# Causal filters on sixteen 32x32 tiles of TensorE, zero rows under short products, and another order of the steps

## What was changed

The four filters become one step. The values lie as 32 channels of each block by four shifts, dealt so that every 32 partitions hold 8 channels with their four shifts, and each 32x32 tile of weights applies four taps of all four filters to those 8 channels (zero weights where a filter has no more taps). Sixteen tiles cover the array, and eight rounds do what 1 + 2 + 4 + 8 rounds did; the four row blocks write four banks. The outputs of a bank are then 8 channels of each of four filters, so the router's weights are loaded in that order by 16 transfers, and the weighted sum adds strided pieces of 8. The zeroing of the edges becomes one product by a column of zeros and ones. The bias product, formerly four of 12 rows and 128 columns, is one of 128 rows and 512 columns; the expert-share product has 128 rows instead of 27, the rest zero. A setup step `s_w` is new, and `ORDER` is another one throughout (its lines are cut here).

```diff
--- before.py
+++ after.py
@@ -30,105 +30,118 @@
 NP = NH * GB
 FIRS = (3, 7, 15, 31)
 FIR_GROUPS = [(f, kg) for f, k in enumerate(FIRS) for kg in range((k + 3) // 4)]
+NKG = 8
 BIG = 1.0e30
 
 
 
 
 ORDER = """
-a_y/0 s_a a_ga/0 a_s0/0 a_y/1 a_km/0 a_kt/0 a_ga/1 a_err/0 a_km/1 a_s0/1 a_kt/1 a_dots/0 a_y/2 a_s0/2 a_y/3 a_c/0
...
+a_y/0 s_a a_ga/0 a_s0/0 a_km/0 s_m a_y/1 a_kt/0 a_err/0 a_s0/1 a_ga/1 a_km/1 a_dots/0 a_y/2 a_kt/1 s_x a_err/1 a_c/0
...
@@ -155,6 +168,7 @@
     ("s_g3", 0): [("wme", ("s_g3", 0)), ("bme", ("s_g3", 0)), ("biases", ("s_g3", 0))],
     ("s_g4", 0): [("rows", ("s_g4", 0))],
     ("s_b1", 0): [("taps", ("s_b1", 0))],
+    ("s_w", 0): [("s", ("s_w", 0))],
     ("a_c", 0): [("u", ("a_c", 0))], ("a_out", 0): [("y", ("a_out", 0))],
     ("x_sc", 0): [("s", ("x_ex", 0))], ("x_pv", 0): [("s", ("x_na", 0))], ("c_sc", 0): [("s", ("c_ex", 0))], ("c_pv", 0): [("s", ("c_na", 0))],
     ("c_ft", 0): [("s", ("c_fa", 0))], ("f_cnt", 0): [("s", ("f_cnt", 0))],
@@ -164,7 +178,7 @@
     ("g_d", 0): [("s", ("g_e0", 0))], ("g_d", 4): [("s", ("g_e1", 0))], ("g_d", 6): [("s", ("g_e3", 0))],
     ("g_b4", 0): [("s", ("g_b5", 0))], ("g_b7", 0): [("s", ("g_e2", 0))],
 }
-for _name in ("b_kk", "b_at"):
+for _name in ("b_kk", "b_at", "b_fir"):
     BANKS[_name, 0] = [(f"h{_k}", (_name, 0)) for _k in range(NH)]
 for _k in range(6):
     BANKS["f_hid", _k] = [("gate", ("f_hid", _k)), ("up", ("f_hid", _k))]
@@ -351,7 +367,7 @@
     for i_ in range(NA):
         tile, sol = sb(f"small{i_}", [P, 940]), sb(f"sol_t{i_}", [P, 160])
         taken = sb(f"taken{i_}", [P, GB, NE], BF16)
-        idx, idx2, top = sb(f"idx{i_}", [P, GB, 8], U32), sb(f"idx2{i_}", [P, GB, 8], U32), sb(f"top{i_}", [P, GB, 27], BF16)[:, :, :]
+        idx, idx2, top = sb(f"idx{i_}", [P, GB, 8], U32), sb(f"idx2{i_}", [P, GB, 8], U32), sb(f"top{i_}", [P, GB, P], BF16)[:, :, :]
         for g_, own, first in ((i_, 0, 40), (i_ + NA, 800, 844)):
             v_ = carve(tile, own, st=(GB, 6), mv=(GB, 2), r=(GB,), nm=(GB,))
             v_.update(carve(tile, first, sbar=(GB,), xbar=(GB,), sq=(GB,), kmdk=(2 * GB,), vec=(3, GB), err=(GB,),
@@ -441,13 +457,13 @@
             a = g % NA
             vsh = slot(g, 8, 4).rearrange("p (c m) -> p c m", c=4)
             kept = dram["xt"][g].rearrange("q (h m) -> (q h) m", h=2)
+            by_row = kept.rearrange("(c u) m -> u c m", c=4)
             o.wait_ge(sem("v_made"), g + 1)
             upper_half(o, g)
             e.dma_start(kept, slot(g, 5)).then_inc(sem(f"v_out{a}"), 16)
             o.wait_ge(sem(f"v_out{a}"), 16 * (g // NA + 1))
             for s in range(4):
-                e.dma_start(vsh[32 * s:32 * s + 32, :, s:],
-                            kept.rearrange("(c p) m -> p c m", c=4)[:, :, 0:GT - s]).then_inc(sem(f"shifted{a}"), 16)
+                e.dma_start(vsh[s:P:4, :, s:], by_row[:, :, 0:GT - s]).then_inc(sem(f"shifted{a}"), 16)
 
         def b_ag(g, k):
             a = g % NA
@@ -525,8 +541,15 @@
         for p_ in ("once_rows", "once_l1"):
             load(p_)
         a_load(EARLY[1], 0)
-        for p_ in ("l1a", "l0f"):
-            load(p_)
+        rw1 = cols["l1a"]["rw1"][0]
+        load("l1a", 0, rw1 + 256)
+        load("l1a", rw1 + 5 * 256)
+        for c in range(4):
+            for f in range(4):
+                src = dram["l1a"][32 * c:32 * c + 32, rw1 + (1 + f) * 256:rw1 + (2 + f) * 256].rearrange("(r u) m -> u r m", r=4)
+                dst = wt("l1a", "rw1", 256, 1024).rearrange("p (r m) -> p r m", r=4)
+                e.dma_start(dst[32 * c + 8 * f:32 * c + 8 * f + 8], src).then_inc(sem("ld_l1a"), 16)
+        load("l0f")
         for g in EARLY:
             c_load(g)
         for p_ in ("l1x", "l1f"):
@@ -628,9 +651,7 @@
 
 
             got("s_g4", -1, "rows")
-            for b in range(GB):
-                e.matmul(f.ap[:, part(b)], bias_pick[0:12, i:i + 1].to_broadcast([12, P]), bias_parts[0:12, :],
-                         start=b == 0, stop=False)
+            e.matmul(b4(f.ap), bias_pick[:, i:i + 1].to_broadcast([P, P]), rep_b(bias_parts[:, :]), start=True, stop=False)
 
         def s_b1(g, k):
             landed(o, "const", "once_rows")
@@ -642,6 +663,12 @@
             m.then_inc(f.filled, 1)
 
 
+        def s_w(g, k):
+            landed(o, "const", "once_l1")
+            f = begin("s_w", g)
+            o.wait_ge(sem("rows_by_shift"), 1)
+            e.matmul(f.ap[:, 0:4 * nfg], t_["rows_by_shift"], wt("once_l1", "fir"), start=True, stop=True).then_inc(f.filled, 1)
+
         def a_y(g, k):
             landed(o, "l0a")
             o.wait_ge(*loaded("xF_in", g))
@@ -844,13 +871,13 @@
             o.wait_ge(sem("thirds_made"), g + 1)
             f = begin("f_gw", g)
             for b in range(GB):
-                m = e.transpose(f.ap.bitcast(BF16)[0:27, part(b)], small[g]["top"][:, b, :], identb[:, :])
+                m = e.transpose(f.ap.bitcast(BF16)[:, part(b)], small[g]["top"][:, b, :], identb[:, :])
             m.then_inc(f.filled, 1)
 
         def f_e(g, k):
             got("f_gw", g)
             f = begin("f_e", g, "s", k)
-            e.matmul(f.ap, expert[0:27, part(k)], expert_shares[g % 2], start=True, stop=True).then_inc(f.filled, 1)
+            e.matmul(f.ap, expert[:, part(k)], expert_shares[g % 2], start=True, stop=True).then_inc(f.filled, 1)
 
         def f_d(g, k):
             got("f_e", g, "s", k)
@@ -909,17 +936,17 @@
 
         def b_fir(g, k):
             o.wait_ge(made, MADE["s_b2"])
-            o.wait_ge(sem("edge_zeroed"), 3 * g + 3)
-            o.wait_ge(sem(f"shifted{g % NA}"), 64 * (g // NA + 1))
-            f = begin("b_fir", g, "s", k)
+            o.wait_ge(sem("edge_zeroed"), g + 1)
+            heads_f = [begin("b_fir", g, f"h{r}") for r in range(4)]
             vsh = slot(g, 8, 4).rearrange("p (c b t) -> p c b t", c=4, b=GB)
-            kgs = [kg for ff, kg in FIR_GROUPS if ff == k]
-            for n, kg in enumerate(kgs):
-                for c in range(4):
-                    col = FIR_GROUPS.index((k, kg)) * 4 + c
-                    m = e.matmul(b4(f.ap)[32 * c:32 * c + 32, :, 4 * kg:], firw[:, col, :],
-                                 vsh[:, c, :, 0:P - 4 * kg], start=n == 0, stop=n == len(kgs) - 1)
-            m.then_inc(f.filled, 1)
+            for kg in range(NKG):
+                for r in range(4):
+                    r_ = slice(32 * r, 32 * r + 32)
+                    for c in range(4):
+                        m = e.matmul(b4(heads_f[r].ap)[32 * c:32 * c + 32, :, 4 * kg:], firw[r_, kg, c, :],
+                                     vsh[r_, c, :, 0:P - 4 * kg], start=kg == 0, stop=kg == NKG - 1)
+                    if kg == NKG - 1:
+                        m.then_inc(heads_f[r].filled, 1)
 
         def by_head(step, g, i):
 
@@ -1010,7 +1037,7 @@
             e.transpose(f.ap[:, 0:P], slot(g, 15)[:, 0:P], ident).then_inc(f.filled, 1)
 
         def b_mx(g, k):
-            got("b_fir", g, "s", k)
+            got("b_fir", g, f"h{k}")
             turn(begin("b_mx", g, "s", k), slot(g, 3 + k))
 
         def b_nF(g, k):
@@ -1219,9 +1246,29 @@
             e.tensor_copy(flat(taps[:, 1:3, :]), f.ap[:, 0:8]).then_inc(f.emptied, 1)
             e.tensor_copy(taps[:, 0, :], wt("l1a", "q_taps")).then_inc(made, 1)
 
+        def s_w(g, k):
+            landed(o, "const", "once_l1")
+            e.tensor_copy(t_["rows_by_shift"].rearrange("p (u s) -> p u s", s=4),
+                          ident.rearrange("p (s u) -> p u s", s=4)).then_inc(sem("rows_by_shift"), 1)
+            f = full("s_w", g)
+            e.tensor_copy(flat(taps_by_row[:, :, :]), f.ap[:, 0:4 * nfg]).then_inc(f.emptied, 1)
+            e.tensor_reduce(eye8[:, :], wt("once_l1", "eye32").rearrange("p (u s) -> p u s", s=4), AX, ALU.add)
+            e.tensor_reduce(shift_col[:, :], ident.rearrange("p (u s) -> p s u", s=4), AX, ALU.add).then_inc(*o.link())
+            o.settle()
+            for j in range(1, 3):
+                e.tensor_tensor(shift_col[:, j:j + 1], shift_col[:, j:j + 1], shift_col[:, j - 1:j], ALU.add).then_inc(*o.link())
+                o.settle()
+
         def s_b2(g, k):
-            e.tensor_tensor(firw[:, :, :], wt("once_l1", "fir").unsqueeze(2).to_broadcast([P, nfg * 4, CH]),
-                            wt("once_l1", "eye32").unsqueeze(1).to_broadcast([P, nfg * 4, CH]), ALU.mult)
+            f = fill("s_w", g)
+            got(f)
+            o.settle()
+            e.memset(firw[:, :, :, :], 0.0).then_inc(*o.link())
+            o.settle()
+            for n, k_ in enumerate(FIRS):
+                first, kgs = FIR_GROUPS.index((n, 0)), (k_ + 3) // 4
+                e.tensor_tensor(firw[:, 0:kgs, :, 8 * n:8 * n + 8], taps_by_row[:, first:first + kgs, :].unsqueeze(3).to_broadcast([P, kgs, 4, 8]),
+                                eye8[:, :].unsqueeze(1).unsqueeze(2).to_broadcast([P, kgs, 4, 8]), ALU.mult)
             landed(o, "const", "l1a")
             e.memset(sides[:, :], 0.0).then_inc(*o.link())
```

(128 more changed lines are left out.)

138 lines of the change are left out of this document (40 added, 98 removed).

## What the kernel has to compute

```python
x = _layernorm(x + L0_attn(x));  x = _layernorm(x + L0_xattn(x, ctx));  x = _layernorm(x + L0_ffn(x))
x = _layernorm(x + L1_attn(x));  x = _layernorm(x + L1_xattn(x, ctx));  x = _layernorm(x + L1_ffn(x))
...
def _fir(x, filt):            # L1_attn: causal, one filter per channel (4 heads x 32)
    b, l, h, d = x.shape
    xc = x.transpose(0, 2, 3, 1).reshape(b, h * d, l)
    y = _causal_dw_conv(xc, filt.reshape(h * d, -1))
    return y.reshape(b, h, d, l).transpose(0, 3, 1, 2)
...
paths = [_fir(v_direct, f) for f in (fir_w3, fir_w7, fir_w15, fir_w31)] + [delta_out]
...
router_in = jnp.concatenate([hidden_states] + [p.reshape(B, L, H * DV) for p in paths], axis=-1)
hmid = jax.nn.gelu(router_in @ router_W1 + router_b1, approximate=False)
...
ctx = sum((probs[..., i:i + 1] * paths[i] for i in range(5)))
o = context_mass[..., None] * ctx + p_value_adj[..., None] * v_direct
```

## Where the time went without the edit

| what | before |
|---|---|
| time, median of 3 runs | 1006.61 us (1004.99 to 1006.76) |
| span of the profiled execution | 1004.1 us |
| TensorE busy | 932.3 us (93%) |
| VectorE busy | 742.6 us (74%) |
| ScalarE busy | 650.3 us (65%) |
| GpSimd busy | 334.5 us (33%) |
| chain that ended last | TensorE 57%, VectorE 27%, ScalarE 8%, GpSimd 4%, issue 3% |
| mean granted TensorE clock | 0.959 |

### Profiler output for the unedited kernel

One profiled execution on the slowest core, in us unless ns is written; L12 is line 12 of the kernel. 1 busy time (PEld: TensorE's weight loads), 2 busy tenths in 40 slices (PEclk: granted clock), 3 DMA queues, 4 the chain that ended last, 5 costly groups with the idle time before them and its releaser, 6 DMA issues.

```text
span 1004.1 us, 22014 instructions
## 1 busy us (share of the span) xinstructions
PE 932.3 (93%) x7958; PEld 593.9 (59%) x7958; DVE 742.6 (74%) x2882; ACT 650.3 (65%) x1474; POOL 334.5 (33%) x720
## 2 busy tenths in 40 slices
PE   6988899999986989999999999999977899999996
PEld 3877574644433556677876656665334555677674
DVE  3556789899899986866374797869999996665514
ACT  5699899866442236679898867765432356787653
POOL 4765342625022012736243331141340022342232
PEclk7999999999987799999999999999986999999998
DMA  9400002030453120100000000223443200000001
GB/s 308 175 2 1 1 1 52 2 83 14 95 128 75 43 70 17 44 22 12 1 12 1 11 11 1 53 60 94 90 97 76 57 21 22 2 11 1 12 1 32
DMA packets 77692, 45.44 MB, mean 45 GB/s; under 512 B 53008, under 2 KB 68880, under 8 KB 77328
## 3 DMA queue, kind: packets, MB, share of 16 engines
q1 hardware_dynamic: 77584, 44.04, 16.5%
HBM read 33.01 MB, written 11.01 MB: 44 GB/s over the span
## 4 chain that ended last, share of the span: by engine, by line
PE 57%; DVE 27%; ACT 8%; POOL 4%; issue 3%; DMA 0%; SPq 0%; POOLq 0%; ACTq 0%; DVEq 0%
PE psum L1101 7%; DVE pool L1588 5%; DVE sol_t L1593 5%; PE psum L558 5%; PE psum L1091 4%; PE psum L859 4%; PE psum L833 3%; PE psum L831 3%; PE psum L994 3%; DVE pool L1531 3%; PE psum L920 3%; PE psum L1085 2%; PE psum L1087 2%; ACT pool L1823 2%; PE psum L567 2%
## 5 line engine op out<-in xcount | busy, mean ns | idle before, releaser
L1809 ACT ACTIVATE pool<-psum 128x512 f32<-128x512 f32 x144 | 84.0, 595 | 64.4 <-PE psum L558 22.4
L2185 POOL TENSOR_SCALAR small<-small 128x4 f32<-128x4 f32 x88 | 22.2, 252 | 283.6 <-DVE small L1173 281.4
L1823 ACT ACTIVATE pool<-pool,small 128x128 f32<-128x128 f32 x224 | 91.5, 486 | 27.3 <-POOL small L2190 27.1
L558 PE MATMUL psum<-sb_const,pool 128*128 128x128 f32 x672 | 100.9, 283 | 6.4 <-ACT pool L1823 2.9
L920 PE MATMUL psum<-pool,firw 128*32 128x512 f32 (+7 forms) x960 | 103.2, 571 | 0.0
L558 PEld LDWEIGHTS psum<-sb_const,pool 128*128 128x128 f32 x672 | 79.3, 145 | 37.9 <-issue 22.3
L2188 POOL TENSOR_TENSOR small<-small,minus_half 128x4 f32<-128x4 f32 x88 | 92.2, 1048 | 7.3
L994 PE MATMUL psum<-pool,sb_l1a 128*128 128x512 f32 x192 | 88.6, 612 | 0.0
L1101 PEld LDWEIGHTS psum<-sb_l1f,pool 128*128 128x128 f32 x640 | 77.2, 192 | 11.3 <-issue 9.5
L1101 PE MATMUL psum<-sb_l1f,pool 128*128 128x128 f32 x640 | 82.8, 278 | 0.0
L1404 DVE TENSOR_TENSOR pool<-pool,psum 128x512 f32<-128x512 f32 x80 | 52.4, 682 | 37.8 <-ACT pool L2095 16.2
(11 more groups left out here) (429 smaller groups left out, 2139.5 us busy)
## 6 DMA issues: line engine op xcount, KB each, us to landing
pool<-scratch_kk SPq DMA_DIRECT2D x18, 256.0 KB, 3.8
pool<-in_cF SPq DMA_DIRECT2D x16, 256.0 KB, 3.1
scratch_kk<-pool SPq DMA_DIRECT2D x10, 256.0 KB, 2.6
pool<-in_xF SPq DMA_DIRECT2D x8, 256.0 KB, 6.2
pool<-in_x SPq DMA_DIRECT2D x8, 256.0 KB, 7.0
...
```

The source lines that it names most:

```text
L558: m = e.transpose(f.ap[:, part(b)], src[:, part(b)], ident)
L1809: e.activation(slot(g, i), f.ap, ACT.Copy).then_inc(f.emptied, 1)
L1823: m = e.activation(dst[:, part(b)], src[:, part(b)], ACT.Identity, bias=v["nm"][:, b:b + 1], scale=v["r"][:, b:b + 1])
```

## Expected

TensorE, busy for 932 of 1004 us, was taken to bound the kernel. It would lose 39 to 53 us, of which 31 to 34 reach the end, giving 973 us, between 953 and 991 in 8 of 10 cases.

## Timing with the edit

The edit saved 2.4% of the run time.

| what | before | after |
|---|---|---|
| time, median | 1005.98 us (4 runs) | 981.43 us (978.24 to 983.58, 4 runs) |
| ratio | | 0.9764 (0.9738 to 0.9789) |
| span of the profiled execution (its own time) | 1004.1 us | 976.4 us (978.24 us) |
| TensorE busy | 932.3 us | 884.8 us |
| TensorE idle in the span | 71.8 us | 91.6 us |

A forecast was written before the change was run, and what follows sets the result against it.

The forecast's parts named there:

- The time of the filter products: TensorE's filter products: 103.2 us become 52.9 if sixteen tiles overlap as fully as four, 67 with about 9 ns fixed per record.
- The short products: Bias and share products on TensorE: bias falls from 12.6 to 9.5 us, shares stay near 14 us.
- The one block of four banks: Filters issued as one step into four banks: costs a little waiting, no size given.
- How much reaches the end: Of TensorE's saving of 39 to 53 us, about two thirds of the middle, 46, reaches the end: 31 to 34 us.
- The forecast's limit: Where two thirds of filter work lies, VectorE is 92% busy with the solve; TensorE's saving there becomes idle time unless reordering helps.
- The other side: Filter tiles not overlapping beyond four: 211 us, 108 more, kernel about 1,110 us; chance of slower by over 0.2%: 0.05.

## Afterwards

### Why the prediction was right in sign and range, and where its steps missed

The forecast was 973 us, between 953 and 991; the kernel took 981.4, against 1006.0 before. The sign and the range held. Two of its steps missed by some 15 us and more, one each way, and they nearly cancelled, so that the time came into the range in part by luck.

**The main cause.** The gain has two sources of like kind and one cost. Sixteen 32x32 tiles in place of four of 128x32 gave 29.7 us (999.9 us against 1029.6 with the old tiles and their layout, order and short products the same). Zero rows up to full height under the bias and share products gave another 18.5 us (981.4 against 999.9 with 12 and 27 rows). The packing asks that the four filters be one step that fills four banks; together with the new order that costs 23.9 us (1029.6 against 1005.7 for the kernel before). The sum, -29.7 - 18.5 + 23.9 = -24.3, agrees with the measured -24.5.

**The time of the filter products: right, at its upper bound.** The forecast gave 52.9 us if sixteen tiles overlap as fully as four, and 67 if each record has a fixed cost of about 9 ns. The trace shows 64.7 us, 31.6 ns for each of 2048 records. A step of the new tiles took 7.95 us for 256 records, 31.1 ns each, and a joined step of the old ones 12.15 us for 120, 101.3 each. If columns alone counted (456 on average in place of 475), sixteen tiles would make about 24.3 ns of the latter; so an estimate of about 7 ns a record is left beside the columns, somewhat less than the 9. What it consists of wasn't tried. The Trainium skill, "TensorE: Matmul & The Clock Gate", section "Measured speedup vs the span model", gives sixteen tiles 10.6 times the rate of one product and four row tiles 3.07 times, and puts column tiles, which the old ones are, within about 5 ns of row tiles. An estimate by that page, with the ratio 3.45 in place of 4, makes the 52.9 us 61.3; the trace is near it with 64.7.

**The short products: missed.** The forecast counted columns: 3 us off the bias products and nothing off the shares. The rows of the bias products did move that little (12.6 to 12.2 us), but the cost of a short product sits between it and its neighbours. Around one bias product the same stretch of TensorE's work took 1.64 us with 12 rows and 1.33 us with 128: later starts on both sides and a slower run of full products behind it. Around two share products, of which only the height was changed, it took 2.01 us with 27 rows and 1.76 with 128. The bias product alone put to full height in the kernel before took it from 1005.7 to 997.5 us, 8.2 of the 9.9 us that 32 times 0.31 make. The Trainium skill, "TensorEngine Tiling (Array Packing)", section "Key Properties", says that a change of the tiling mode drains TensorE. If a product of 12 rows among products of 128 is such a change, which no run here shows by itself, the trace agrees, with 0.31 us for a change to 12 rows and back.

**The one block of four banks: missed.** The forecast gave it a little waiting. In the kernel before, with nothing else changed, the four filter steps made one, at the place of the last of them, took it from 1005.7 to 1040.7 us; whether the later place or the hold on four banks costs the more stays open. TensorE's idle time rose by 23.6 us, and ScalarE waited 41.5 us for filters instead of 21.4. The shorter step of the new tiles brings that wait to 15.8 us, and the new order is worth 24.4 us to the new products (981.4 against 1005.8 with the order of before), 11.1 to the old.

**How much reaches the end: too high, and the loss put in the wrong place.** TensorE's busy time fell by 47.5 us, within the forecast 39 to 53, but 24.5 came out, about half and not two thirds. The forecast gave the lost part to VectorE, busy for over 90% of these stretches. The runs show it in the joined step and the new order. With the old tiles and short products in that step and order TensorE already was idle for 87.3 us and busy for 938.1, against 71.8 and 932.3 in the kernel before. From there to the changed kernel its busy time fell by 53.3 us and the span by 49.0 (1025.4 to 976.4): what the products saved came out nearly whole. As much as the added idle time stands in two waits ahead of the first products behind the solve, 11.8 and 10.0 us. With the old tiles under the new order they were 10.6 and 9.7, so the lighter work doesn't make them; under the order of before, with the filters joined too, the longest one there was 4.8 us. The second ends when right-hand sides, sent to memory and fetched back, have landed. VectorE was busy for 18.92 of the 20 us around the second, but the trace doesn't show that TensorE waits for it there. The forecast's limit fits better what would come next: with half of the filter rounds left out, 27.5 us more of filter products vanished, TensorE was busy for 16.0 less, and the kernel took 974.5 us, only 6.9 less, while VectorE stayed at 93.59 of 100 us between 200 and 300 us. That VectorE is the cause there is argued and not shown.

**The other side:** sixteen tiles that don't overlap beyond four at once would have held 211 us. At 31.6 ns a record, against 107 with the old tiles, that didn't happen.
